# Sinkhorn stage of a language model block: rounds without a loop, score projections in two row tiles, routing in four pieces, beta ahead of alpha

## The edit

Four edits, all in the Sinkhorn stage. (1) The hardware loop over rounds 3 to 12 is replaced by written-out code for all rounds. (2) The four projections of slot 0 use only the 64 rows in which their weights are not zero: rows 0 to 63 for the first and third, rows 64 to 127 for the second and fourth; the two weight tiles are no longer cleared. (3) The 20 routing steps of VectorE, which stood together in slot 0, are placed in slots 0, 2, 6 and 8. (4) GpSimd makes beta and the scaled values first and alpha behind them, and VectorE waits for alpha in slot 3.

```diff
--- before.py
+++ after.py
@@ -972,12 +972,7 @@
 
         def over_rounds(e, step):
 
-            for k in range(-2, 3):
-                step(k, k % 2)
-            with e.Fori(0, (SETS - 6) // 2) as j:
-                step(j * 2 + 3, 1)
-                step(j * 2 + 4, 0)
-            for k in range(SETS - 3, SETS + 4):
+            for k in range(-2, SETS + 4):
                 step(k, k % 2)
 
 
@@ -988,7 +983,7 @@
             @block.gpsimd
             def _(e):
                 e.memset(minus_half[:], -0.5)
-                for t in (wu, wm, wv, valb, ub, vb):
+                for t in (wv, valb, ub, vb):
                     ins = e.memset(t[:], 0.0)
                 ins.then_inc(s.const, 1)
                 for n, count in per_set.items():
@@ -1089,24 +1084,27 @@
                         e.tensor_tensor(split(z[side[t]]), split(xc[side[t]]), bcast(m["rstd"][:], D),
                                         ALU.mult).then_inc(sems["z_" + t], 1)
 
+                def scale(k, n, f, other, out):
+                    e.tensor_tensor(prod[:], f[:], other[:], ALU.mult).then_inc(s.pool, 1)
+                    e.wait_ge(s.pool, G(k) * 6 + n * 3 + 1)
+                    e.tensor_tensor(inv[:], prod[:], minus_half[:], ALU.pow).then_inc(s.pool, 1)
+                    e.wait_ge(s.pool, G(k) * 6 + n * 3 + 2)
+                    e.tensor_tensor(out[:], f[:], inv[:], ALU.mult).then_inc(s.pool, 1)
+                    e.wait_ge(s.pool, G(k) * 6 + n * 3 + 3)
+
                 def step(k, par):
                     if live(k - 1):
 
                         e.wait_ge(s.fin, G(k))
-                        for n, (f, other) in enumerate(((u, kv), (v, ku))):
-                            e.tensor_tensor(prod[:], f[:], other[:], ALU.mult).then_inc(s.pool, 1)
-                            e.wait_ge(s.pool, G(k - 1) * 6 + n * 3 + 1)
-                            e.tensor_tensor(inv[:], prod[:], minus_half[:], ALU.pow).then_inc(s.pool, 1)
-                            e.wait_ge(s.pool, G(k - 1) * 6 + n * 3 + 2)
-                            e.tensor_tensor((alpha, beta)[n][:], f[:], inv[:], ALU.mult).then_inc(s.pool, 1)
-                            e.wait_ge(s.pool, G(k - 1) * 6 + n * 3 + 3)
-
+
+                        scale(k - 1, 0, v, ku, beta)
                         e.wait_ge(s.out_ps, G(k - 1))
                         e.wait_ge(s.val, G(k))
                         for h in range(AH):
                             ins = e.tensor_tensor(valb[:, :, h, 0:AHD], val[:, 1 - par, :, h, :],
                                                   bcast(beta[:, h, :], AHD), ALU.mult)
                         ins.then_inc(s.valb, 1)
+                        scale(k - 1, 1, u, kv, alpha)
                     scaled("f", k + 2)
                     if live(k - 1):
                         e.wait_ge(s.res, G(k))
@@ -1227,42 +1225,40 @@
                         e.wait_ge(sems["sqtotal_" + t], G(k) + 1)
                         e.tensor_scalar(m["var"][:], m["sqtotal"][:], EPS, None, ALU.add).then_inc(sems["var_" + t], 1)
 
-                def route(k):
-
-
-                    n = [0]
-
-                    def then(ins):
-
-                        n[0] += 1
-                        ins.then_inc(s.routed, 1)
-                        e.wait_ge(s.routed, G(k) * ROUTE_STEPS + n[0])
-
-                    def pick(values, largest, out):
-
-                        then(e.tensor_reduce(largest[:], values[:], AX.X, ALU.max))
-                        then(e.tensor_tensor(equal[:], values[:], over(largest), ALU.is_equal))
-                        then(e.tensor_tensor(equal[:], equal[:], mid(c.priority[:], SB), ALU.mult))
-                        then(e.tensor_reduce(rank[:], equal[:], AX.X, ALU.max))
-                        then(e.tensor_tensor(out[:], equal[:], over(rank), ALU.is_equal))
-
-                    over = lambda t: bcast(t[:], EXPERTS)
+                over = lambda t: bcast(t[:], EXPERTS)
+
+                def route(k, n, ins):
+
+                    ins.then_inc(s.routed, 1)
+                    if n < ROUTE_STEPS:
+                        e.wait_ge(s.routed, G(k) * ROUTE_STEPS + n)
+
+                def pick(k, n, values, largest, out):
+
+                    route(k, n, e.tensor_reduce(largest[:], values[:], AX.X, ALU.max))
+                    route(k, n + 1, e.tensor_tensor(equal[:], values[:], over(largest), ALU.is_equal))
+                    route(k, n + 2, e.tensor_tensor(equal[:], equal[:], mid(c.priority[:], SB), ALU.mult))
+                    route(k, n + 3, e.tensor_reduce(rank[:], equal[:], AX.X, ALU.max))
+                    route(k, n + 4, e.tensor_tensor(out[:], equal[:], over(rank), ALU.is_equal))
+
+                def probabilities(k):
                     e.wait_ge(s.p_exped, G(k) + 1)
-                    then(e.tensor_reduce(ptotal[:], probs[:], AX.X, ALU.add))
-                    then(e.reciprocal(ptotal[:], ptotal[:]))
-                    then(e.tensor_tensor(probs[:], probs[:], over(ptotal), ALU.mult))
-                    pick(probs, first, picked)
-
-                    then(e.tensor_scalar(rest[:], picked[:], -2.0, None, ALU.mult))
-                    then(e.tensor_tensor(rest[:], rest[:], probs[:], ALU.add))
-                    pick(rest, second, both)
-                    then(e.tensor_tensor(both[:], both[:], picked[:], ALU.add))
-                    then(e.tensor_tensor(both[:], both[:], probs[:], ALU.mult))
-                    then(e.tensor_tensor(ptotal[:], first[:], second[:], ALU.add))
-                    then(e.reciprocal(ptotal[:], ptotal[:]))
-                    e.tensor_tensor(c.gates[:, ds(k * (SB * EXPERTS), SB * EXPERTS)].rearrange(
-                        "p (b e) -> p b e", e=EXPERTS), both[:], over(ptotal), ALU.mult).then_inc(s.routed, 1)
-                    assert n[0] + 1 == ROUTE_STEPS
+                    route(k, 1, e.tensor_reduce(ptotal[:], probs[:], AX.X, ALU.add))
+                    route(k, 2, e.reciprocal(ptotal[:], ptotal[:]))
+                    route(k, 3, e.tensor_tensor(probs[:], probs[:], over(ptotal), ALU.mult))
+
+                def pick_second(k):
+                    route(k, 9, e.tensor_scalar(rest[:], picked[:], -2.0, None, ALU.mult))
+                    route(k, 10, e.tensor_tensor(rest[:], rest[:], probs[:], ALU.add))
+                    pick(k, 11, rest, second, both)
+
+                def gates(k):
+                    route(k, 16, e.tensor_tensor(both[:], both[:], picked[:], ALU.add))
+                    route(k, 17, e.tensor_tensor(both[:], both[:], probs[:], ALU.mult))
+                    route(k, 18, e.tensor_tensor(ptotal[:], first[:], second[:], ALU.add))
+                    route(k, 19, e.reciprocal(ptotal[:], ptotal[:]))
+                    route(k, 20, e.tensor_tensor(c.gates[:, ds(k * (SB * EXPERTS), SB * EXPERTS)].rearrange(
+                        "p (b e) -> p b e", e=EXPERTS), both[:], over(ptotal), ALU.mult))
 
                 def step(k, par):
                     sums = bank[7][:, 0:P].rearrange("p (h r) -> p h r", h=AH)[:, :, 0:SB]
@@ -1321,12 +1317,20 @@
                             e.tensor_tensor(logit[:], logit[:], bcast(peak[:], EXPERTS),
                                             ALU.subtract).then_inc(s.shifted, 1)
                         if t == 0 and live(k - 3):
-                            route(k - 3)
+                            probabilities(k - 3)
+                        if t == 2 and live(k - 3):
+                            pick(k - 3, 4, probs, first, picked)
+                        if t == 6 and live(k - 3):
+                            pick_second(k - 3)
+                        if t == 8 and live(k - 3):
+                            gates(k - 3)
                         if t == 10 and live(k - 2):
                             e.wait_ge(s.hi, G(k - 1))
                             e.tensor_tensor(z16[:, :, 1, :], split(z["back"]), z16[:, :, 0, :],
                                             ALU.subtract).then_inc(s.lo, 1)
                         if t == 3 and live(k - 1):
+
+                            e.wait_ge(s.pool, G(k) * 6)
                             for n in range(2):
                                 e.wait_ge(s.back, G(k - 1) * 2 + n + 1)
                                 e.tensor_tensor(
@@ -1400,8 +1404,11 @@
                             e.wait_ge(s.zset, G(k + 2))
 
                             e.wait_ge(s.exped, G(k + 1) * UNITS)
+
                             for n, (wt, m) in enumerate(((wu, 0), (wu, 1), (wm, 0), (wm, 1))):
-                                e.matmul(bank[n][:], wt[:, m, :], zset[:], start=True, stop=True).then_inc(s.ut_ps, 1)
+                                rws = slice(m * D, (m + 1) * D)
+                                e.matmul(bank[n][:], wt[rws, m, :], zset[rws, :], start=True,
+                                         stop=True).then_inc(s.ut_ps, 1)
                         if t == 0 and live(k - 3):
                             e.wait_ge(s.lo, G(k - 2))
```

## What the kernel has to compute

```python
h = _L0_tok_ref(x, pos_S, ...)
h = h + _L0_attn_ref(_layernorm(h, axis=-1), ...)
h = h + _L0_ffn_ref(_layernorm(h, axis=-1), ...)

def _sinkhorn(log_scores, tau):                 # inside _L0_attn_ref
    la = log_scores / tau
    for _ in range(5):
        la = la - logsumexp(la, axis=-1, keepdims=True)
        la = la - logsumexp(la, axis=-2, keepdims=True)
    la = la - 0.5 * (logsumexp(la, axis=-1, keepdims=True) + logsumexp(la, axis=-2, keepdims=True))
    return jnp.exp(la)

# _L0_attn_ref: mixed scores of 4 heads of 16, from q k^T, its transpose and q q^T
attn = _sinkhorn(mixed, tau)
out = jnp.einsum('bhij,bhjd->bhid', attn, v)
return out @ W_proj + b_proj

# _L0_ffn_ref, routing
probs = softmax(xt @ Wr + br)
top_p, top_idx = jax.lax.top_k(probs, 2)
weights = top_p / top_p.sum(axis=-1, keepdims=True)
```

## The kernel as it stood

| what | value |
|---|---|
| time, median of 3 runs | 4110.83 us (4108.8 to 4121.61) |
| the profiled execution, its own time | 4107.4 us |
| its span | 4105.6 us |
| TensorE matmul busy, whole span | 3604.1 us (88%) |
| VectorE, ScalarE, GpSimd busy, whole span | 2539.0 us (62%), 2646.6 us (64%), 2184.4 us (53%) |
| mean granted TensorE clock | 0.971 of full speed |

### Its profile

The page is one execution under the profiler, slowest core; times in us unless marked ns, Lnnn a source line. Parts: engine busy times, 40 slices in busy tenths (PEclk is TensorE's granted clock), DMA queues, the critical chain, the costliest instruction groups (busy, mean ns, idle before and its releaser), DMA issues. The chain is left out here.

```text
span 4105.6 us, 142441 instructions
## 1 busy us (share of the span) xinstructions
PE 3604.1 (88%) x52145; PEld 2352.9 (57%) x52145; DVE 2539.0 (62%) x4871; ACT 2646.6 (64%) x5079; POOL 2184.4 (53%) x3044
## 2 busy tenths in 40 slices
PE   5889988988889889988999895988988898499999
PEld 3555555555555555555555553777777777344443
DVE  5877777777777777777777774445554554322222
ACT  2788878887888788878888884333333332266665
POOL 3766666666666666666666652244344343333333
PEclk7999999999999999999999997999999999699999
DMA  3322222222223223222233220000000000123332
GB/s 100 91 85 86 84 85 82 83 84 85 82 83 88 84 84 87 86 84 82 84 89 88 82 79 1 2 3 3 2 3 3 3 2 3 26 67 77 71 72 61
DMA packets 247587, 250.75 MB, mean 61 GB/s; under 512 B 42321, under 2 KB 242385, under 8 KB 242897
## 3 DMA queue, kind: packets, MB, share of 16 engines
q1 hardware_dynamic: 247120, 244.29, 21.4%
HBM read 138.81 MB, written 105.38 MB: 59 GB/s over the span
## 5 line engine op out<-in xcount | busy, mean ns | idle before, releaser
L404 DVE TENSOR_REDUCE mx<-scores 128x8 bf16<-128x1024 f32 x768 | 937.9, 1221 | 521.3 <-PE scores L698 513.4
L574 ACT ACTIVATE prob<-scores 128x512 f32<-128x512 f32 x768 | 457.8, 596 | 232.1 <-PE scores L716 220.0
L577 ACT ACTIVATE prob<-biased 128x512 f32<-128x512 f32 x768 | 485.0, 631 | 186.0 <-DVE biased L414 184.5
L528 POOL TENSOR_TENSOR rstd<-var,minus_half 128x4 f32<-128x4 f32 x384 | 394.7, 1028 | 291.0 <-DVE var L481 290.9
L414 DVE TENSOR_TENSOR biased<-scores,bias 128x512 f32<-128x512 f32 x768 | 521.9, 679 | 0.0
L733 PE MATMUL attended<-prob,v 128*32 128x128 f32 x12288 | 496.5, 279 | 12.8 <-issue 11.9
L710 PE MATMUL scores<-neg_ident,mx 128*128 128x128 bf16 x6144 | 479.2, 221 | 1.4 <-DVE mx L404 1.4
L698 PE MATMUL scores<-right,left 32*128 32x128 f16 x6144 | 305.1, 217 | 189.6 <-ACT prob L574 138.8
L716 PE MATMUL scores<-bias,ident 128*128 128x512 f16 x1536 | 460.3, 381 | 0.0
L1647 ACT ACTIVATE m_hid<-m_bank,m_b 128x512 f32<-128x512 f32 x512 | 324.0, 683 | 204.7 <-PE m_bank L1608 204.7
L733 PEld LDWEIGHTS attended<-prob,v 128*32 128x32 f32 x12288 | 290.1, 109 | 190.7 <-issue 110.5
(11 more groups left out here) (272 smaller groups left out, 6908.1 us busy)
## 6 DMA issues: line engine op xcount, KB each, us to landing
q_image<-qt SPq DMA_DIRECT2D x768, 128.0 KB
left<-q_image SPq DMA_DIRECT2D x384, 128.0 KB, 2.1
right<-q_image SPq DMA_DIRECT2D x384, 128.0 KB, 2.2
m_gate_rows<-gates_dram SPq DMA_DIRECT2D x64, 512.0 KB, 6.2
out<-x_sb SPq DMA_DIRECT2D x8, 512.0 KB, 3.8
moe_w_sb<-moe_w SPq DMA_DIRECT2D x1, 1024.0 KB, 6.6
hid<-mlp SPq DMA_DIRECT2D x1, 768.0 KB, 4.6
bias<-c_bias SPq DMA_DIRECT2D x2, 256.0 KB, 3.2
```

The costliest lines, as they stand in the source:

```text
L404: e.tensor_reduce(mx[:, 2 * (pair % 2):2 * (pair % 2) + 2, :], pairs_ps[:, pair % 2].rearrange("p h (b t) -> p h b t", t=S), AX.X, ALU.max ...
L528: e.tensor_tensor(rstd[:], var[:], c.minus_half[:, 0:GB], ALU.pow).then_inc(rooted, 1)
L574: e.activation(prob[:, 2 * pair + 1, :], score_ps[(2 * pair + 1) % SBANKS][:], ACT.Exp, scale=SCALE).then_inc(s.exped, 1)
L577: e.activation(prob[:, 2 * pair, :], biased[:, pair % 2, :], ACT.Exp, scale=SCALE).then_inc(s.exped, 1)
```

## Timing with the edit

The kernel now needs 2.1% less time.

The changed kernel takes 4023.08 us (median of 4 runs, 4019.36 to 4028.65); the kernel before took 4109.82 us beside it. The ratio is 0.9785, 95% interval 0.9774 to 0.9797: 2.15% faster, about 87 us.

The account below looks back on a forecast made before the run. The prediction took TensorE to set the pace in most slots of the Sinkhorn stage. 2.6 us a round over about 14 rounds, 37 us, plus some 16 us for the loop gave about 53 us: 4058 us, range 4028 to 4090.

Parts of the forecast that it names:

- the loop's head: Loop over the rounds: writing it out takes away the waits there, 13.9 us in four, some 16 with entry and exit.
- a rival: Written-out rounds: straight-line code stalls in fetching, 3.6 us in each of 22 rounds, 79 us; near 4150 us; chance slower 0.05.
- the beta order: GpSimd, beta first: takes away TensorE's 0.45 us wait for the scaled values, which would otherwise grow as slots ahead shrink.
- The row tiles: Four projections on TensorE: 64-row passes of neighbouring projections overlap, five steps of eight, an estimated 1.3 us saved per round.
- the wait for the second factor: TensorE waiting on VectorE's routing: spreading the routing takes away this wait of 1.37 us.
- VectorE's moved routing pieces: Slots 2, 6 and 8: they must fit VectorE's idle time; 0.5 us a round given back.
- the end of the stage: Last round and the stretch behind it: no term of its own; the forecast counted about 14 rounds at 2.6 us each.

## Looking back

### Why the prediction was right in direction and too small

**The main cause.** TensorE's own order of work through slots 0 to 2 (the first three of a round's eleven half iterations) set the length of the Sinkhorn stage, and the scaled values that GpSimd makes for slot 2 stood close behind it. In the rounds with routing TensorE comes to these values 3.9 to 4.8 us sooner after the change, and GpSimd has them ready 8.3 us behind the last sums instead of 14.5 to 14.9. With alpha put back ahead of beta, all else as changed, the kernel took 4111.15 us (ratio to before 0.9996, 0.9986 to 1.0007): the other three parts gain nothing alone. With beta first alone, on the kernel before, the time fell by 23 us; together they gain 87 us. With alpha first TensorE waited 54.9 us for the scaled values (8.1 us in the kernel before, 0.2 us in the changed one), and from the first to the last sums it was busy 26 us longer than in the changed kernel: what the shorter slots give, the wait and the slower products take back.

**What was right.** That the stage is bound by TensorE and that VectorE's and GpSimd's busy time does not matter (both are as busy as before, to within 5 us); that the routing delayed the second factor, the vector that VectorE writes for slot 2; that the written-out code removes the waits at the loop's head and brings none of its own (a rival had code without a loop stall for 3.6 us in every round and the kernel end near 4150 us: no such wait is in the trace); that the beta order guards against a wait that would grow. Its price for this wait, 0.45 us in each of 14 rounds, came near by luck: before, TensorE waited 1.89 us in each of the first two rounds, 0.45 us in two more and not at all in ten, 4.7 us against 6.3 us.

**The row tiles** were put at 1.3 us a round, on the order that two passes of one product cannot overlap. One round shows 3.54 us before and 1.92 us after, 1.6 us; with full rows put back rounds took 56.42 us instead of 54.79, and the kernel 4043.41 us instead of 4023.08. So four products of 512 columns went 1.84 times as fast. The Trainium skill, TensorEngine Tiling (Array Packing), section Theoretical Speedup, gives up to 2 times for a dimension of at most 64; the 1.84 times here agree.

**The first step that failed: a wait priced as idle time alone.** The prediction put the wait for the second factor at 1.37 us. In nine of the twelve rounds with routing TensorE's 64 products behind that wait also ran slow, 2.9 to 3.6 us where others took 1.95 us, some 12 us in all. The prediction read its wait from one of the three rounds in which they did not. Round 13 before, the row and the window of the same products, then the row in one round after:

```profile
3353.77 3.54 PE L1395 MATMUL a_bank<-xt,a_vb 128*32 128x128 f32 x64 [1.39 <-DVE a_vb L1285]
```

```profile
3353.77:3357.31 3.54, 3.54 (x65) 3.03 (x66) 1.95 (x4) 0.63 (x1) 2.93 (x6) 0.53 0.02 5
```

```profile
3297.26 1.95 PE L1399 MATMUL a_bank<-xt,a_vb 128*32 128x128 f32 x64
```

The granted clock was 0.53 in that window, near the lower of its two levels (1.2 GHz of 2.4), and 1.00 in the 8.7 us ahead of it and behind it; after, it is 1.00 over all the rounds. The Trainium skill, TensorE: Matmul & The Clock Gate, section What's actually happening, says that TensorE's clock follows how busy the engine has been recently; the fall behind this wait agrees. From the start of slot 0 in this round, slot 1 starts 1.6 us earlier after the change (the row tiles), slot 2 another 1.46 us (the wait), the scaled values' products another 1.6 us (the clock); VectorE's moved routing pieces then give back 1.2 us, mostly in two waits of 0.19 and 0.78 us for row maxima, where 0.5 us was foreseen. Net 3.5 us instead of 2.6 us. With the routing put back together the wait returned as 1.86 us, products behind it took up to 3.3 us in seven of twelve rounds, and the kernel took 4052.03 us.

**The loop's head** was put at 16 us by the waits for issue, and the same step failed there. Before, behind one of the waits:

```profile
2980.33 2.48 PE L1395 MATMUL a_bank<-xt,diag_ones 128*32 128x128 f32 x64 [3.48 <-issue]
2982.74 3.10 PE L1404 MATMUL a_units<-a_zset,a_wu 128*128 128x512 f32 x4
```

Elsewhere these rows take 1.95 and 1.98 us. The four rounds behind a head took 63.6 us on average where most of the others took 58.5 (20.4 us in all); with the loop put back it was 5.4 us a head and 0.4 us in each other round of the loop, and the kernel took 4053.55 us.

**The second step that failed: the end of the stage, put at nothing.** It is the largest term that was missed. The prediction counted 14 like rounds, at a length of 61.20 us that is no round's (most took 58.5 us), and nothing behind them. The last round has no next set's scores in it, so its slots were already short before, TensorE already waited 2.57 and 3.42 us there, and its products were slow: 46.35 us fell to 38.34. From the last sums to the experts' first transposes 61.49 us fell to 52.28, 6.5 us of it the wait for the scaled values (13.37 to 6.87 us) and 2.8 us a wait of the transposes for the normalized values, which the spread routing no longer delays (9.80 to 6.95 us; with the routing put back together it is 9.82 us again). Together 17 us; beta first alone, on the kernel before, brought 12.5 us of it.

**And one loss.** The stretch ahead of the first sums took 120.44 us instead of 113.56; with full rows put back alone it took 113.5 us.

The sum over the two profiled executions, in us: 14 intervals without the heads' excess, 50.0 (37 foreseen); heads 20.4 (16); last round 8.0 (0); behind it 9.2 (0); ahead of the first sums -6.9 (0); the parts outside the stage -1.9. That is 78.8, the difference of the two spans (4105.6 - 4026.8). The medians differ by 87 us; the profiled execution of after is the slowest of its four.

### What to carry to other kernels

When one engine's line is shortened, ask for each of its inputs how late it may come after the change, not how long it is waited for now: an input that is waited for 0.45 us today can eat the whole gain tomorrow. Price a wait of TensorE with the slower products that follow it in the trace, and read the first and last rounds of a pipeline separately, because there the slack of the steady rounds is already gone. Parts of a change that hang together are not additive: undone one at a time, the loop, the row tiles, the spread routing and the beta order cost 30, 20, 29 and 88 us, nearly twice the 87 us that they gained together.

### What the runs showed of the hardware that had not been expected

TensorE's clock fell behind short waits: after 1.39 us for the second factor, in a round in which TensorE was busy for nine tenths of the time, the granted clock was 0.53 while 64 products took 3.54 us instead of 1.95. The same wait did not always bring it: with beta first alone on the kernel before, behind a wait of 1.89 us, they took 1.95 us in one round and 3.64 us in another.

With the row tiles the clock also rose later. Ahead of the first sums, in the changed kernel and then in the kernel with full rows put back (length, busy PE, PEld, DVE, ACT, POOL, then the clock):

```profile
2545.00:2565.00 20.00, 16.67 (x107) 11.33 (x108) 6.89 (x11) 6.74 (x11) 2.71 (x3) 0.59 0.00 1
2565.00:2590.00 25.00, 22.98 (x178) 18.31 (x181) 9.13 (x15) 8.34 (x15) 2.68 (x2) 0.50 0.00 1
```

```profile
2545.00:2565.00 20.00, 15.97 (x135) 10.36 (x134) 8.19 (x14) 8.04 (x13) 2.68 (x2) 0.88 0.00 1
2565.00:2590.00 25.00, 19.97 (x258) 14.85 (x260) 7.95 (x16) 10.08 (x19) 2.68 (x2) 0.93 0.01 2
```

With row tiles the granted clock was 0.50, the lower of the two levels (1.2 GHz of 2.4), through the second stretch; with full rows 0.93. In the four profiled executions with row tiles, one of each kernel, the stretch from the tower's last transposes to the first sums took 120.4 us twice and 115.0 us twice; in the three with full rows 112.9 to 113.6 us. So the tiles cost something here, but whether 1.5 or 7 us differs between the executions; why the shorter products go with a later rise, and what decides its size, stays open.
